# A delta-rule loop in four quarters of two batches, half a solution apart on VectorE

## The diff under test

Four quarters of two batches take the place of two streams of four. A quarter has one residual bank and one state bank (before, two residual banks for a stream), and its own semaphores for every step. VectorE's 28 instructions of a chunk lie in 28 slots: quarter q takes every second slot from slot 7q on, so that two quarters are always interleaved, one half a solution behind the other, and the last quarter ends inside the next chunk. The values are put into two banks by one ScalarE instruction, after both quarters of the pair have saved their second block of the residual. Each residual is saved by quarter. Added lines of the diff, cut to its core; the lines that they replace are in the listing above:

```diff
-STREAMS = 2
-BS = B // STREAMS
+QUARTERS = 4
+QB = B // QUARTERS
...
-        def state_bank(x, part):
...
+        def state_bank(q):
+
+            return psum[4 + q][:, 0:32 * QB]
+
+        def residual_bank(q):
+
+            return psum[q][:, 0:C * QB]
+
+        def own(q):
+            return slice(q * QB, (q + 1) * QB)
...
+                def residuals(c, u, q):
+
+                    if q == 0:
                         pe.wait_ge(keys_ready, c + 1)
+                    pe.wait_ge(v_kept[q // 2], c + 1)
+                    pass_gate(pe, s_ready[q], c + 1, gate)
+                    for b in range(q * QB, (q + 1) * QB):
                         for w in range(4):
                             rows = slice(32 * w, 32 * w + 32)
+                            mm = nc.tensor.matmul(residual_bank(q)[rows, C * (b % QB):C * (b % QB + 1)], state[rows, b, :],
                                                   keys[rows, u, b, :], start=False, stop=True, skip_group_check=True)
+                    mm.then_inc(r_psum[q], 1)
...
+                def add_updates(c, u, q, half, uses):
+                    if q == 0 and u == 0:
                         pe.wait_ge(rows_ready[half], 128 * uses)
+                    pass_gate(pe, u_ready[q], c + 1, gate)
+                    for w in range(4):
+                        rows = slice(32 * w, 32 * w + 16 + C)
+                        mm = nc.tensor.matmul(state_bank(q)[32 * w:32 * w + 32, :], k_rows[rows, half, u, q, :],
+                                              u_rows[rows, u, q, 0:64], start=False, stop=False, skip_group_check=True)
+                    mm.then_inc(s_psum[q], 1)
...
-                def body(c, u, first, turn, half, uses, bank, tile, behind):
-                    residuals(c, u, 0, bank)
+                def body(c, u, first, turn, half, uses, tile, column):
+                    v, other = behind(u, half)
+                    residuals(c, u, 0)
                     if not first:
-                        add_updates(c - 1, (u - 1) % RING, 1, half if u > 0 else 1 - half, None)
-                    residuals(c, u, 1, bank)
+                        add_updates(c - 1, v, 2, other, None)
+                    residuals(c, u, 1)
+                    if not first:
+                        add_updates(c - 1, v, 3, other, None)
+                    residuals(c, u, 2)
                     add_updates(c, u, 0, half, uses)
+                    residuals(c, u, 3)
+                    add_updates(c, u, 1, half, uses)
                 chunks(pe, body)
...
+                def keep_rest(c, q):
+
+                    pass_gate(act, first_made[q], c + 1, act_gate)
+                    nc.scalar.activation(coupling[:, q, :, :, SUB],
+                                         residual_bank(q).rearrange("p (b t) -> p b t", t=C)[:, :, SUB:C],
+                                         ACT.Identity).then_inc(rest_kept[q], 1)
+
+                def put_values(c, pair):
+
                     nc.scalar.activation(
+                        banks[:, 2 * pair:2 * pair + 2, 0:C * QB].rearrange("p (o q) n -> p o q n", o=1),
+                        v_all[:, bass.ds(c, 1), 2 * pair * QB:2 * (pair + 1) * QB, :].rearrange("p o (q b) t -> p o q (b t)", q=2),
+                        ACT.Identity).then_inc(v_kept[pair], 1)
+
+                def put_next(c, pair):
+
+                    act.wait_ge(rest_kept[2 * pair], c + 1)
+                    pass_gate(act, rest_kept[2 * pair + 1], c + 1, act_gate)
+                    put_values(c + 1, pair)
+
+                def new_state(c, q):
+                    act.wait_ge(s_psum[q], c + 1)
+                    for head in range(2):
+                        ins = nc.scalar.activation(
+                            state[:, own(q), F * head:F * head + F],
+                            state_bank(q).rearrange("p (b k) -> p b k", k=32)[:, :, F * head:F * head + F],
+                            ACT.Identity, scale=masks[:, head:head + 1])
+                    ins.then_inc(s_ready[q], 1)
+
+                def body(c, u, first, turn, half, uses, tile, column):
+                    keep_rest(c, 0)
                     if not first:
+                        new_state(c - 1, 2)
+                    keep_rest(c, 1)
+                    if not first:
+                        new_state(c - 1, 3)
+                    put_next(c, 0)
                     if tile is not None:
+                        for q in range(QUARTERS - 1):
+                            act.wait_ge(s_ready[q], c + 1)
+                        pass_gate(act, s_ready[QUARTERS - 1], c + 1, act_gate)
                         nc.scalar.activation(snaps[:, bass.ds(tile, 1), :, :].rearrange("p o b k -> p (o b k)"),
                                              state[:].rearrange("p b k -> p (b k)"), ACT.Identity).then_inc(snap_kept, 1)
+                    keep_rest(c, 2)
                     if tile is not None:
                         act.wait_ge(snap_kept, tile + 1)
                     new_state(c, 0)
+                    keep_rest(c, 3)
+                    new_state(c, 1)
+                    put_next(c, 1)
                 act.wait_ge(opened, 1)
...
+                def step(c, u, half, q, k):
+                    inv1, cross, inv2 = (coef[:, half, own(q), u, n * SUB * SUB:(n + 1) * SUB * SUB].rearrange(
+                        "p b (t s) -> p b t s", s=SUB) for n in range(3))
+
+                    def along(values):
+                        return values.unsqueeze(2).broadcast_to([128, QB, SUB, SUB])
+
+                    if k == 0:
+                        dve.wait_ge(r_psum[q], c + 1)
+                        r_1 = residual_bank(q).rearrange("p (b t) -> p b t", t=C)[:, :, 0:SUB]
+                        nc.vector.tensor_tensor(prod[:, q], inv1, along(r_1), ALU.mult).then_inc(first_made[q], 1)
+                    if k == 1:
+                        dve.wait_ge(first_made[q], c + 1)
+                        nc.vector.tensor_reduce(u_pad[:, u, own(q), 0:SUB], prod[:, q], AX.X, ALU.add).then_inc(solved[q], 1)
+                    if k == 2:
+                        dve.wait_ge(solved[q], SOLVE * c + 1)
+                        nc.vector.tensor_tensor(coupling[:, q, :, :, 0:SUB], cross, along(u_pad[:, u, own(q), 0:SUB]), ALU.mult
+                                                ).then_inc(solved[q], 1)
+                    if k == 3:
+                        dve.wait_ge(rest_kept[q], c + 1)
+                        dve.wait_ge(solved[q], SOLVE * c + 2)
+                        nc.vector.tensor_reduce(coupled[:, q], coupling[:, q], AX.X, ALU.add).then_inc(solved[q], 1)
+                    if k == 4:
+                        dve.wait_ge(solved[q], SOLVE * c + 3)
+                        nc.vector.tensor_tensor(prod[:, q], inv2, along(coupled[:, q]), ALU.mult).then_inc(solved[q], 1)
+                    if k == 5:
+                        dve.wait_ge(solved[q], SOLVE * c + 4)
+                        nc.vector.tensor_reduce(u_pad[:, u, own(q), SUB:C], prod[:, q], AX.X, ALU.add).then_inc(solved[q], 1)
+                    if k == 6:
+                        dve.wait_ge(solved[q], SOLVE * c + SOLVE)
+                        nc.vector.transpose(u_rows[:, u, q], u_pad[:, u, own(q), :].rearrange("p b k -> p (b k)")[:, 0:64]
+                                            ).then_inc(u_ready[q], 1)
+
+                def body(c, u, first, turn, half, uses, tile, column):
+                    v, other = behind(u, half)
+                    dve.wait_ge(u_kept, c + 1)
+                    if u == 0:
+                        dve.wait_ge(coef_ready[half], 16 * uses)
+                    for slot in range(4 * 7):
+                        for q in range(QUARTERS):
+                            k = slot - 7 * q
+                            if k % 2 == 0 and 0 <= k <= 12:
+                                step(c, u, half, q, k // 2)
+                            elif k % 2 == 0 and 0 <= k + 28 <= 12 and not first:
+                                step(c - 1, v, other, q, (k + 28) // 2)
+                        if u == 0 and not first and slot == 6:
+                            dve.sem_inc(coef_free, 1)
                 chunks(dve, body)
+                for k in (4, 5, 6):
+                    step(NCH - 1, RING - 1, 0, 3, k)
```

More of the change, by code:

```diff
@@ L1343, with delta_rule @@
 PADDED = 64 * (TURNS + 1)
-def delta_rule(nc, io, k_all, v_all, u_all, snaps, k_turned_dram, coef_dram, psum, ident):
+def delta_rule(nc, io, k_all, v_all, u_all, snaps, k_turned_dram, coef_dram, banks, psum, ident):
     with Memory(nc, "delta") as m:
@@ L1350, in delta_rule @@
         keys = m.sbuf("keys", [128, RING, B, C])
-        k_rows = m.sbuf("k_rows", [128, 2, RING, B // 2, 32])
+        k_rows = m.sbuf("k_rows", [128, 2, RING, QUARTERS, 32])
         coef = m.sbuf("coef", [128, 2, B, RING, NCOEF])
         state = m.sbuf("state", [128, B, 32])
-        prod = m.sbuf("prod", [128, STREAMS, BS, SUB, SUB])
```

(103 more changed lines are left out.)

56 lines of the change are left out of this document (1 added, 55 removed).

## What the kernel has to compute

```python
h = conv1d(x)                         # 9 taps, 64 -> 128 channels
h = h + attention(layernorm(h))       # 8 heads of 16
h = h + one_expert_per_batch(layernorm(h))
# delta rule: B = 8, L = 750, 8 heads of 16
q, k = q / norm(q), k / norm(k)
S = zeros(B, 8, 16, 16)
for t in range(750):
    pred = einsum('bhk,bhkv->bhv', k[t], S)
    S = S + einsum('bhk,bhv->bhkv', k[t], beta[t] * (v[t] - pred))
    y[t] = einsum('bhk,bhkv->bhv', q[t], S)
h = h + layernorm_affine(y) @ Wo
h = h + hashed_experts(layernorm(h))  # 64 experts, 2 for each row
```

## The kernel as it stood

| what | value |
|---|---|
| time, median of 3 (lowest to highest) | 1822.68 us (1819.43 to 1828.68) |
| profiled execution, time and span | 1828.36 us, span 1826.6 us |
| mean granted TensorE clock | 0.744 of full |
| delta loop: first and last start of residual matmuls (L1476) | 943.4 and 1261.2 us |
| PE / DVE / ACT / POOL busy in the whole span | 1297.3 / 1000.7 / 950.0 / 445.0 us |
| L1512 ScalarE, residual saved (128x20) | x150, 206 ns each |
| L1529 ScalarE, state copy (128x32) | x596, 291 ns each |
| L1520 ScalarE, values into PSUM (128x40) | 229 ns each |

### Profiler output for the unedited kernel

One profiled execution on the slowest core, in us unless ns is written; L12 is line 12 of the kernel. 1 busy time (PEld: TensorE's weight loads), 2 busy tenths in 40 slices (PEclk: granted clock), 3 DMA queues, 4 the chain that ended last, 5 costly groups with the idle time before them and its releaser, 6 DMA issues. The chain is left out here.

```text
span 1826.6 us, 53010 instructions
## 1 busy us (share of the span) xinstructions
PE 1297.3 (71%) x16296; PEld 864.5 (47%) x16296; DVE 1000.7 (55%) x4300; ACT 950.0 (52%) x2614; POOL 445.0 (24%) x535
## 2 busy tenths in 40 slices
PE   7665399999999457645636666666887730999990
PEld 4344134343343345422324555554665520999990
DVE  1378423333333556658958999996577750333333
ACT  1143399999998224552324555554233120887770
POOL 0023200000000151136611111111045663455550
PEclk9866599999999568978755555555655555999995
DMA  3012533333331630053442332231011115866647
GB/s 80 5 51 93 116 51 49 49 49 48 49 48 12 258 90 26 26 123 142 189 173 71 92 89 74 89 89 30 3 24 33 37 33 163 245 206 205 209 126 207
DMA packets 151669, 171.38 MB, mean 94 GB/s; under 512 B 44295, under 2 KB 128413, under 8 KB 149662
## 3 DMA queue, kind: packets, MB, share of 16 engines
q1 hardware_dynamic: 131846, 137.56, 28.1%
q0 software_dynamic: 13504, 26.54, 4.5%
q10 hardware_dynamic: 6232, 6.14, 1.2%
HBM read 105.26 MB, written 69.60 MB: 96 GB/s over the span
## 5 line engine op out<-in xcount | busy, mean ns | idle before, releaser
L653 ACT ACTIVATE att_e<-tower_banks,att_guard 125x750 f32<-125x750 f32 x384 | 337.1, 882 | 29.4 <-PE tower_banks L568 22.8
L568 PE MATMUL tower_banks<-att_piece_b,att_piece_a 96*125 96x375 bf16 x768 | 207.4, 353 | 19.6 <-issue 7.8
L1476 PE MATMUL tower_banks<-delta_keys,delta_state 32*32 32x10 f32 x4800 | 114.7, 204 | 105.6 <-ACT delta_state L1529 99.1
L1476 PEld LDWEIGHTS tower_banks<-delta_keys,delta_state 32*32 32x32 f32 x4800 | 100.5, 144 | 140.7 <-issue 137.0
L582 PE MATMUL tower_banks<-att_e,att_values 125*32 125x375 f32 x1536 | 161.5, 492 | 0.0
L2186 POOL DMA_INDIRECT result_rows<-experts_y,experts_index x128 | 128.1, 1001 | 132.4 <-DVE experts_y L2309 105.0
L568 PEld LDWEIGHTS tower_banks<-att_piece_b,att_piece_a 96*125 96x125 bf16 x768 | 75.2, 137 | 176.7 <-ACT att_e L653 167.5
L1718 POOL DMA_INDIRECT slot_rows<-finish_rows,finish_slot_in x96 | 114.8, 1196 | 138.3 <-ACT finish_rows L1935 107.5
L2264 ACT ACTIVATE experts_inner<-tower_banks,routing_b 128x240 f32<-128x240 f32 x256 | 105.6, 463 | 44.6 <-PE tower_banks L2219 44.1
L2219 PE MATMUL tower_banks<-experts_xT,experts_w_chunks 128*128 128x240 f32 x512 | 116.2, 370 | 14.7 <-issue 14.0
L1242 PE MATMUL tower_banks<-coef_products,tower_block_sum 128*128 128x504 f32 (+5 forms) x192 | 80.0, 563 | 64.7 <-ACTq L1280 45.1
(11 more groups left out here) (273 smaller groups left out, 2567.5 us busy)
## 6 DMA issues: line engine op xcount, KB each, us to landing
routing_w<-moe_w SPq DMA_DIRECT2D x128, 256.0 KB
chunk_coefficients<-coef_out SPq DMA_DIRECT2D x8, 2812.5 KB
delta_coef<-chunk_coefficients SPq DMA_DIRECT2D x25, 900.0 KB, 5.1
head_pieces<-heads_pieces SPq DMA_DIRECT2D x8, 1125.0 KB, 5.1
att_piece_a<-head_pieces SPq DMA_DIRECT2D x96, 93.8 KB
att_piece_b<-head_pieces SPq DMA_DIRECT2D x96, 93.8 KB
slot_rows<-mix_zeros POOLq DMA_DIRECT2D x6, 1290.0 KB, 12.4
experts_x<-slot_rows SPq DMA_DIRECT2D x64, 120.9 KB
```

Source lines behind the costliest of these rows:

```text
L568: mm = nc.tensor.matmul(psum[2 * (q % 2) + half][0:TT, 0:HALF], piece_a[:, g, q, j * TT:(j + 1) * TT], piece_b[:, g, q, half * HALF:(half ...
L653: nc.scalar.activation(e[0:TT, s % EBUFS, q, :].rearrange("p (a t) -> p a t", a=2), psum_banks[0:TT, 2 * (q % 2):2 * (q % 2) + 2, 0:HALF], ...
L1476: mm = nc.tensor.matmul(psum[2 * x + bank][rows, C * b:C * (b + 1)], state[rows, b, :], keys[rows, u, b, :], start=False, stop=True, skip_ ...
```

## Forecast, written ahead of the run

VectorE was taken to bound the delta loop, at an estimated 3.6 us a chunk against a quarter's chain of 3.35 and ScalarE's 3.0. A gain of 0.5 us times 75 chunks, 37 us, gave 1786 us, between 1770 and 1810.

## On the chip

New time over old: 0.9912, so faster.

The changed kernel takes 1810.41 us (median of 6 runs, 1805.01 to 1813.74) against 1823.9 us for the kernel before (median of 6). The medians differ by 13.5 us; the ratio over the runs is 0.9912, 95% interval 0.9895 to 0.9928, which comes to 16 us, where 37 us were expected. The time lies just outside the stated range.

The account below looks back on a forecast made before the run.

Parts of the forecast that it names:

- VectorE sets the pace in the loop: Delta loop, 75 chunks in about 319 us: VectorE's 28 instructions a chunk are busy 261.7 of 290 us.
- The offset removes the joint stop after two transposes: Solve in the delta loop: one quarter's end overlaps another's middle, so the 0.44 us of two transposes and gap leaves no joint stop.
- A chunk falls from 4.09 to 3.6 us: Steady chunk of the delta loop: 4.09 us before, an estimated 3.6 after, gain 0.5 us.
- 28 equal steps: VectorE's work in a chunk: 28 times 0.127, 3.55 us, with slower transposes an estimated 3.6.
- a quarter's way round: Chain of one quarter: solve 1.52, transpose 0.22, updates 0.5, state copies 0.5, residual matmuls 0.45, starts 0.15: 3.35 us.
- The few long waits stay: VectorE's 27.5 us idle before its first product: whatever is not the steady gap was left in.
- 75 chunks gain alike: Delta loop: gain of 0.5 us a chunk, times 75, 37 us.
- The way to a slower kernel: In-order ScalarE: 0.2 us more for each of four copies' turns stalls VectorE; chunk 4.3 us, about 1835 us; slower 0.05.

## Review

### Why the prediction was right in direction and wrong in size and cause

The main cause of the measured gain is the finer hand-over of the residuals from TensorE to VectorE, which the quarters' own semaphores bring, and not the offset of half a solution. With the offset alone undone, the ratio to the kernel before was 0.9912, the same as the changed kernel's. When VectorE in that kernel also had to await the residuals of both quarters of a pair, the ratio was 0.9985 (0.9968 to 1.0003). The loop had become 16.0 us shorter without the offset (313.2 to 297.2); this one wait took 12.5 of them back. The rest has another cause, which no run separates; in the traces it shows most in the stop at mid-chunk, which stayed at 0.29 us with that wait, against 0.43 before.

- **VectorE sets the pace in the loop.** Right: it was 0.90 busy before and 0.95 after. One fulfilled wait more on it for each quarter moved the kernel's ratio from 0.9912 to 0.9969, about 10 us; one less moved it to 0.9877, about 6 us.
- **The offset removes the joint stop after two transposes.** This is the step that failed. Before, 0.43 us passed from the transposes of a stream to the next first product in the middle of a chunk, and 0.56 at its head. The prediction saw that the next residuals arrive just then, but took it that only a second quarter in mid-solution could fill the stop. It was a wait for 32 matmuls of 0.76 us, which ended 0.06 and 0.13 us ahead of the product in the chunk shown, and with a signal of their own the first 16 let VectorE begin (timeline of the kernel before, mid-chunk; VectorE's product starts at 1001.84):

```profile
1001.02 0.76 PE L1476 MATMUL tower_banks<-delta_keys,delta_state 32*32 32x10 f32 x32 [0.63 <-ACT delta_state L1529]
```

  Quarters in lockstep with their own signals stop for 0.29 and 0.37 us only. On top of that the offset gains 0.05 us a steady chunk and gives it back in the chunk of a turn in which the state is copied away (4.03 us with the offset, 3.74 without), so that a turn takes 23.06 us with it and 23.04 without. In the first nine chunks the traces have it 3.6 us ahead (44.4 against 48.0 us), which the ratios do not show.
- **Each quarter has its own bank.** The Trainium skill, "PSUM — Partial Sum Buffer", section on bank collisions, asks for semaphores on PSUM "by **bank × quadrant**", not by address; by it, VectorE may not read one half of a bank while TensorE writes the other, and with both halves in one bank a signal by half would be of no use. No run here shows a collision: the early hand-over was tried only with a bank for each quarter.
- **A chunk falls from 4.09 to 3.6 us.** The term was mis-sized at both ends: the mean steady chunk was 4.05 us before and is 3.72 now, so the gain is 0.33 us and not 0.49; over 75 chunks that is 12 of the missing 18 us in the loop. The sum counted 28 equal steps. Two terms lift it after: three of the four coupled sums of a chunk pay about 0.06 us for a second wait, where two did before (about 0.05 us each), and the stop at the chunk's head stands 0.08 us above a plain step. With one wait in place of two at the coupled sum, transpose to first product fell from 0.32 to 0.26 us and the loop from 294.0 to 289.4; with a fulfilled wait added to the last sum of each quarter the loop took 308.2 us.
- **Fulfilled waits.** The prediction had no term for them. The Trainium skill, "VectorE: DVE Perf Modes", section on the DRAIN, says of eight copies with a semaphore after each that "the semaphore costs nothing extra here". These steps are 0.2 us long with a start every 0.12 us, and a second wait on one of them cost 0.06 to 0.07 us; one wait against none was not tried.
- **The stop at a chunk's head.** It was not foreseen: 0.21 us instead of 0.12 to 0.13. TensorE began quarter 0's residuals 0.39 us after the updates ahead of them, where other quarters took 0.18 to 0.24. With its extra wait for the keys moved elsewhere this became 0.19, and the quarter that took the wait went from 0.25 to 0.40 us. The kernel gained little by it, 1.9 us in the loop. The prediction's sum for a quarter's way round, 3.35 us, lacked the order of TensorE's work: in the chunk shown the state copies of quarter 0 end at 1003.58, but TensorE awaits and runs quarter 2's updates first (1003.59) and starts quarter 0's residuals at 1003.98, 0.40 us after the state was ready.
- **The few long waits stay.** Not quite. The two special chunks of a turn cost 0.76 us beyond steady ones, 0.47 before, some 3.5 us in twelve turns. At the loop's branch TensorE starts the residuals late, and VectorE idles (timeline of the changed kernel):

```profile
1034.05 0.44 PE L1485 MATMUL tower_banks<-delta_u_rows,delta_k_rows 26*32 26x64 f32 x8 [0.32 <-DVE delta_u_rows L1609]
...
1034.78 0.40 PE L1475 MATMUL tower_banks<-delta_keys,delta_state 32*32 32x10 f32 x16 [0.29 <-issue]
...
1035.43 0.21 DVE L1589 TENSOR_TENSOR delta_prod<-delta_coef,tower_banks 128x50 f32<-128x50 f32 x1 [0.44 <-PE tower_banks L1475]
```

  Between the two groups of matmuls TensorE's sequencer, which reads the instructions ahead of the engine, works on the compare-and-branch of the loop for 0.21 us, from 1034.19. It does so in every turn, and from updates to residuals it is 0.73 us there, against 0.36 in a steady chunk. Before, TensorE stood waiting for ScalarE at that point, and it was 1.20 us with the branch and 1.23 in steady chunks.
- **75 chunks gain alike.** The first nine took 45.3 us before and 44.4 after, 0.9 gained instead of 3.0 at the steady rate: about 2 us more of the shortfall. Together 12, 3.5 and 2 us account for the 18 us between the 37 expected and the loop's 19.2. The last 3 us, from 19 in the loop to 16 in the kernel, are within what single runs differ by.
- **The way to a slower kernel**, ScalarE falling behind with its extra copies, did not come: it was busy 191.65 of 270 us, and of the 12.3 us that VectorE idled before its first products 10.6 were put down to TensorE.

Open: why the mid-chunk residuals come earlier than before even when they are handed over in pairs, and with it what ScalarE's hand-overs by quarter bring on their own. That kernel still had a turn 0.60 us shorter than the kernel before. The early signal alone, put into the kernel before, was not tried either.

### What to carry to other kernels

When an engine stops right as its input arrives, look first at how much of the input it awaits: one signal after the first half, with that half in its own PSUM bank, was worth 12.5 us of this loop, and the reordered pipeline on top of it nothing that the kernel's time shows. Before engines are staggered, run the same resources without the stagger. Where steps take 0.12 us each, count second waits as work: two producers that count on one semaphore save one, if nothing else needs them apart.

### What the runs showed of the hardware that was not expected

A second wait of a VectorE instruction delayed its start by 0.07 us though it had long been fulfilled (0.19 instead of 0.12 us from start to start) where the trace has it as a semaphore instruction of its own, 0.02 us long. Where a register instruction carried it, in quarter 0's steps, it cost nothing. On TensorE the wait for the keys, with its register instruction, went with a delay of 0.15 to 0.2 us between two groups of matmuls, wherever it was put. The loop's compare-and-branch took 0.21 us on TensorE and 0.06 on VectorE, the same before and after the change. A transpose of 128x64 did not slow the rate of VectorE: with one wait less, its successor started after 0.16 us, and the one after that after only 0.09.
